# Five fp32 groups in place of six in the first layer of a two-layer field-interaction kernel, with single row loads copied twice

### What is the reference?

```python
B, F, E = (1024, 64, 32); H1, H2 = (64, 64)

def _cin_layer(x0, hidden, W, b, n_fields, h_prev):
    Wr = W.reshape(W.shape[0], n_fields, h_prev)
    z = jnp.einsum('ofh,bef,beh->boe', Wr, x0, hidden) + b[:, None]
    return jax.nn.relu(z)

x0 = jnp.transpose(x, (0, 2, 1))
z1 = _cin_layer(x0, x0, W1, b1, F, F)              # W1: (128, 64*64)
direct1, nxt = (z1[:, :H1, :], z1[:, H1:, :])
hidden1 = jnp.transpose(nxt, (0, 2, 1))
z2 = _cin_layer(x0, hidden1, W2, b2, F, H1)        # W2: (64, 64*64)
out = jnp.concatenate([direct1, z2], axis=1)
return jnp.sum(out, axis=-1)                       # (1024, 128)
```

### What was edited?

Group 5 becomes a split group: ScalarE rounds its four tiles, GpSimd makes their rests, and TensorE takes it like the later groups. VectorE makes all four tiles of groups 3, 4 and 5 (GpSimd's three are dropped) and takes 5 ahead of 6. The coarse rows of groups 2 to 6 are loaded once, to 64 partitions, and ScalarE copies them twice to PSUM, to the lower and the upper 64. TensorE takes group 3's first tile last. The order of some instructions of ScalarE and VectorE changes.

```diff
-WHOLE = 6
+WHOLE = 5
 def vector_order():
-    for q in (*range(WHOLE - 1), WHOLE, WHOLE - 1):
+    for q in range(WHOLE + 2):
         yield 1, q
     yield 2, 0
     yield 2, 1
-    yield 1, WHOLE + 1
+    yield 1, WHOLE + 2
...
-HELPED1 = (3, 4, 5)
+SINGLE = (2, 3, 4, 5, 6)
...
+        def rows_parts(q):
+            return 1 if q in SINGLE else 2
...
# load_coarse
-                for u in range(2):
+                for u in range(rows_parts(q)):
                     sp.dma_start(coarse_rows(q)[F * u:F * u + F], ...
# sync engine's order
             load_fine(1, 2, 2)
+            load_coarse(5)
             load_coarse(6)
-            load_coarse(5)
# GpSimd
-            help1(3)
-            split_weights(0)
-            split_weights(1)
-            help1(4)
-            split_weights(2)
-            split_weights(3)
-            help1(5)
+            for q in range(L1G):
+                split_weights(q)
...
+            for a in range(NA):
+                rest(WHOLE, a)
             for k in range(FIRST_K - 1, LAST_K + 2):
# VectorE
-            for a in range(NA - 1):
+            for a in range(NA):
                 if a == 2:
                     dve.wait_ge(fine_ready[1], fine_count(1))
                 tile1(4, a)
+            dve.wait_ge(copied, copies(seq1(5)))
+            for a in range(NA):
+                tile1(5, a)
             group1(6)
-            dve.wait_ge(copied, copies(seq1(5)))
-            for a in range(NA - 1):
-                tile1(5, a)
+            group2(0)
+            reduce1(0)
+            group2(1)
             dve.wait_ge(diag_hi_made, 1)
             nc.vector.tensor_tensor(diag_r[SQ:2 * SQ, :], ...
-            group2(0)
-            reduce1(0)
-            group2(1)
             group1(7)
# TensorE
-                        for q in range(2 * k, 2 * k + 2):
-                            for a in range(NA):
+                        for q in range(2 * k, min(2 * k + 2, WHOLE)):
+                            for a in (1, 2, 3, 0) if q == L1G - 1 else range(NA):
                                 whole1(q, a)
+                        if q == WHOLE - 1 and WHOLE % 2:
+                            group1(WHOLE)
# ScalarE
-                nc.scalar.activation(coarse_ps[:, s % 2], coarse_rows(q), ACT.Copy).then_inc(copied, 1)
+                if q in SINGLE:
+                    for u in range(2):
+                        cp = nc.scalar.activation(coarse_ps[F * u:F * u + F, s % 2], coarse_rows(q)[0:F], ACT.Copy)
+                    cp.then_inc(copied, 1)
+                else:
+                    nc.scalar.activation(coarse_ps[:, s % 2], coarse_rows(q), ACT.Copy).then_inc(copied, 1)
...
             round_w1(3)
+            copy1(4)
             upper_square(3)
             act.wait_ge(small_loaded, 16)
             square(1)
-            copy1(4)
+            copy1(5)
             copy1(6)
-            copy1(5)
-            read_direct(0)
+            for a in range(NA):
+                round_high(5, a)
             read_hidden(0)
             copy2(0)
+            read_direct(0)
             split_diag()
```

More of the change, by code:

```diff
@@ L196, in cin_program @@
         first_pairs = sem("first_pairs")
-        helped1_made = sem("helped1_made")
         pairs_made = sem("pairs_made")
@@ L243, in xc_count @@
         def xc_count(q):
-            return 32 * (q // XC - (q > max(EARLY)))
+            return sum(rows_parts(k) * 16 for k in range(2, q + 1) if k not in EARLY and (q - k) % XC == 0)
+        def rows_parts(q):
+            return 1 if q in SINGLE else 2
         def coarse_rows(q):
@@ L251, in coarse_ready @@
             if q in EARLY:
-                engine.wait_ge(early_rows[EARLY[q]], 32)
+                engine.wait_ge(early_rows[EARLY[q]], 16 * rows_parts(q))
             else:
@@ L258, in weights @@
             return stage[:, q // 2, :, q % 2, k]
-        def last_tile(q):
-            return NA - 1 - (q in HELPED1)
         def squares_count(c, h):
@@ L310, in load_coarse @@
                     sp.wait_ge(copied, copies(seq1(last)))
-                    if last in HELPED1:
-                        sp.wait_ge(helped1_made, HELPED1.index(last) + 1)
-                for u in range(2):
+                for u in range(rows_parts(q)):
                     sp.dma_start(coarse_rows(q)[F * u:F * u + F], x_rows(xT, 8 * (q % L1G + 1), q // L1G)).then_inc(
@@ L330, in rotate_hidden @@
                         sp.wait_ge(copied, copies(seq1(q)))
-                        sp.wait_ge(helped1_made, HELPED1.index(q) + 1)
                 if last >= 0:
@@ L528, in group1 @@
                 dve.wait_ge(copied, copies(s))
-                if q in (5, 6):
+                if q == 6:
                     dve.wait_ge(tiles1_used, 2 * NA)
@@ L532, in group1 @@
                     dve.wait_ge(tiles1_used, (q - PAIRS1 + 1) * NA)
-                n = NA - (q in HELPED1)
-                nc.vector.tensor_tensor(products1(q)[:, 0:n], x_fine[:, c % FINE, 0:n], spread(s, n),
+                nc.vector.tensor_tensor(products1(q), x_fine[:, c % FINE], spread(s),
                                         ALU.mult).then_inc(pairs_made, 1)
@@ L540, in tile1 @@
                 nc.vector.tensor_tensor(products1(q)[:, a], x_fine[:, c % FINE, a], coarse_ps[:, s % 2],
-                                        ALU.mult).then_inc(pairs_made if a == last_tile(q) else first_pairs, 1)
+                                        ALU.mult).then_inc(pairs_made if a == NA - 1 else first_pairs, 1)
             def group2(g):
@@ L665, in whole1 @@
                     pe.wait_ge(w1_late_summed, a + 1)
-                if a > last_tile(q):
-                    pe.wait_ge(helped1_made, HELPED1.index(q) + 1)
-                elif a == last_tile(q) or q == 3:
+                if a == NA - 1 or q == 3:
                     pe.wait_ge(pairs_made, seq1(q) + 1)
@@ L674, in whole1 @@
                 else:
-                    pe.wait_ge(first_pairs, 3 * (NA - 1) + (NA - 2) * (q - L1G) + a + 1)
+                    pe.wait_ge(first_pairs, (q - 1) * (NA - 1) + a + 1)
                 for h in range(2):
@@ L678, in whole1 @@
                                           products1(q)[:, a, h * HALF:(h + 1) * HALF],
-                                          start=False, stop=(k == L1G - 1 and a == NA - 1))
+                                          start=False, stop=(k == L1G - 1 and a == 0))
                 mm.then_inc(tiles1_used, 1)
@@ L847, in round_high @@
                 t = (q - WHOLE) * NA + a
-                act.wait_ge(pairs_made, seq1(q) + 1)
+                if q == WHOLE and a < NA - 1:
+                    act.wait_ge(first_pairs, (q - 1) * (NA - 1) + a + 1)
+                else:
+                    act.wait_ge(pairs_made, seq1(q) + 1)
                 if q % L1G == L1G - 1 and a == 0:
```

### What did one profiled run look like?

How to read it: one execution, slowest core, us unless ns; L and a number is a source line. 1 busy time by engine, 2 the same in 40 slices (tenths; PEclk the granted TensorE clock), 3 DMA queues, 4 the chain that set the end, 5 groups by cost and what they waited for, 6 DMA issues and landing times.

```text
span 1644.2 us, 19923 instructions
## 1 busy us (share of the span) xinstructions
PE 1635.7 (99%) x7210; PEld 867.7 (53%) x7210; DVE 1565.4 (95%) x467; ACT 1171.8 (71%) x1318; POOL 1555.2 (95%) x706
## 2 busy tenths in 40 slices
PE   9999999999999999999999999999999999999998
PEld 4454555545545555455455555554554555545542
DVE  5999999999999999999999999999999999999977
ACT  2777777677777777777777777777777777677752
POOL 3799999999999999999999999999999999999984
PEclk9999999999999999999999999999999999999999
DMA  9876656766567676567665676756766656766433
GB/s 233 195 184 163 149 139 156 179 154 164 137 152 178 152 163 150 140 167 170 163 149 140 153 179 152 167 142 152 169 160 164 148 141 161 179 154 157 112 79 79
DMA packets 78083, 255.67 MB, mean 155 GB/s; under 512 B 14496, under 2 KB 15648, under 8 KB 77856
## 3 DMA queue, kind: packets, MB, share of 16 engines
q1 hardware_dynamic: 77840, 254.34, 65.4%
q10 hardware_dynamic: 144, 0.07, 0.0%
HBM read 136.38 MB, written 0.52 MB: 83 GB/s over the span
## 4 chain that ended last, share of the span: by engine, by line
PE 95%; DMA 2%; DVE 1%; SPq 1%; ACT 1%; POOL 1%; issue 0%; ACTq 0%
PE z L722 54%; PE z L692 27%; PE z L701 13%; PE z L654 2%; DMA h_coarse<-xT 1%; DMA x_coarse<-xT 1%; POOL low L477 1%; DVE pairs L556 0%; DVE pairs L534 0%; SPq L358 0%; SPq L362 0%; SPq L314 0%; ACT h_base L865 0%; ACT relus L881 0%; ACT high L854 0%
## 5 line engine op out<-in xcount | busy, mean ns | idle before, releaser
L477 POOL TENSOR_TENSOR low<-pairs,high 128x1024 fp32r<-128x1024 f32 x488 | 1156.0, 2390 | 34.2 <-ACT high L854 34.1
L556 DVE TENSOR_TENSOR pairs<-x_fine,coarse_ps 128x3072 f32<-128x3072 f32 (+1 forms) x256 | 977.2, 3858 | 8.8 <-PE z L722 8.6
L722 PE MATMUL z<-pairs,w 128*64 128x512 f32 x4096 | 893.9, 594 | 0.0
L854 ACT ACTIVATE high<-pairs 128x1024 fp32r<-128x1024 f32 x488 | 501.1, 1051 | 275.4 <-DVE pairs L534 176.7
L722 PEld LDWEIGHTS z<-pairs,w 128*64 128x64 f32 x4096 | 288.8, 137 | 572.5 <-issue 571.2
L534 DVE TENSOR_TENSOR pairs<-x_fine,coarse_ps 128x4096 f32<-128x4096 f32 (+1 forms) x123 | 542.0, 4407 | 43.4 <-PE z L701 40.2
L692 PE MATMUL z<-high,w_hi 128*128 128x512 f32 x976 | 380.7, 390 | 0.0
L692 PE MATMUL z<-high,w_lo 128*128 128x512 f32 x976 | 380.5, 390 | 0.0
L493 POOL TENSOR_TENSOR pairs<-x_fine,h_coarse 128x1024 f32<-128x1024 f32 x125 | 298.0, 2384 | 5.9 <-PE z L722 5.9
L844 ACT ACTIVATE coarse_ps<-h_coarse 128x1024 f32<-128x1024 f32 x217 | 220.9, 1018 | 79.7 <-DMA h_coarse<-h_base 66.9
L701 PE MATMUL z<-low,w_hi 128*128 128x512 f32 x976 | 242.1, 390 | 1.6 <-POOL low L477 1.6
(11 more groups left out here) (43 smaller groups left out, 268.2 us busy)
## 6 DMA issues: line engine op xcount, KB each, us to landing
h_coarse<-h_base SPq DMA_DIRECT2D x434, 256.0 KB, 4.4
x_coarse<-xT SPq DMA_DIRECT2D x248, 256.0 KB, 7.0
x_fine<-xT SPq DMA_DIRECT2D x128, 256.0 KB, 7.1
x_fine<-xT SPq DMA_DIRECT2D x64, 512.0 KB, 6.7
pairs<-h_base SPq DMA_DIRECT2D x14, 256.0 KB, 5.1
pairs<-w1t SPq DMA_DIRECT2D x8, 256.0 KB, 10.8
h_coarse<-xT SPq DMA_DIRECT2D x4, 256.0 KB, 17.8
w<-w2t SPq DMA_DIRECT2D x1, 1024.0 KB, 20.6
```

The lines of the kernel that those rows point to most:

```text
L477: nc.gpsimd.tensor_tensor(low1[:, q % PAIRS1, a], pairs1[:, q % PAIRS1, a], high1[:, t % HIGHS].bitcast(fp32), ALU.subtract).then_inc(lo_m ...
L556: nc.vector.tensor_tensor(products2(g)[:, 0:n], x_fine[:, c % FINE, 0:n], spread(s, n), ALU.mult).then_inc(pairs_made, 1)
L722: mm = nc.tensor.matmul(z2[F * h:F * h + F, c % 2], w2[:, NA * b + a, :], products2(g)[:, a, h * HALF:(h + 1) * HALF], start=(b == 0 and a ...
L854: nc.scalar.activation(high1[:, t % HIGHS], pairs1[:, q % PAIRS1, a], ACT.Copy).then_inc(hi_made, 1)
```

### What were the times without the change?

| | |
|---|---|
| median of 3 runs | 1643.35 us (1643.31 to 1644.34) |
| profiled execution, its own time | 1646.0 us |
| its span | 1644.2 us |
| TensorE busy (matmul) | 1635.7 us, 99% |
| VectorE / GpSimd / ScalarE busy | 1565.4 / 1555.2 / 1171.8 us |
| granted TensorE clock, mean | 0.999 |
| page row of second layer's matmuls (L722), 4096 instructions | 893.9 us busy |
| page row of whole groups' matmuls (L677), 96 instructions | 42.0 us busy |
| transfers of coarse rows (L314), 256 KB each | median 7.0 us to landing, 17.8 us for the four of groups 4 and 5 |

### What was predicted before the run?

TensorE was taken to bound the kernel (1635.7 of 1644.2 us busy), but the gain to be VectorE's: group 5's earlier start less two added tiles, group 7 about 2 us earlier, sum about -2.3 us; 1641.0 us, range 1638.8 to 1643.2.

### What happened to the run time?

Change in run time: +0.15%.

The change makes the kernel slower: 1646.58 us (median of 13 runs, 1645.54 to 1648.83) beside 1643.57 us for the kernel before on the same chips (median of 13, 1643.16 to 1648.2). The medians lie 3.0 us apart, 0.18%. The ratio is 1.0015, with a 95% interval of 1.0008 to 1.0022: small, but clear of zero, and not the 2.3 us gain of the forecast, whose range ended at 1643.2 us.

What follows compares the result with a forecast made beforehand.

Steps and rivals of the forecast that it cites:

- TensorE gains 1.5 us by a split group 5: TensorE, first 100 us: a whole group costs 7.0 us, a split one 5.46 us, so group 5 gives back 1.5 us.
- A wait of 1.59 us for GpSimd: TensorE's wait for GpSimd's last rest of group 7, 1.59 us, could go as well.
- a loss of 1.2 us to a lower clock: Behind TensorE's wait for GpSimd, 64 second-layer matmuls took 15.17 us in place of 13.97; this loss could go.
- half a microsecond ahead of one tile of group 3: TensorE stood half a microsecond before group 3's first tile; taking that tile last hides it.
- VectorE's order of work sets the gain, and later nothing is given back: GpSimd has to follow, so the gain is what VectorE gains; later GpSimd's round is shorter than TensorE's, so nothing is lost.
- The rows of group 5 come about 6 us earlier: Some 1.5 MB less ahead of them, about 6 us; minus a second copy of 1.03 us, VectorE starts group 5 near 37.4.
- Group 7 starts about 2 us earlier, near 55 us: On VectorE, group 5's earlier start and two tiles more at 1.18 us leave group 7 about 2 us earlier.
- Two tiles more on VectorE, 2.4 us, are the risk: If rows don't land earlier, VectorE's two tiles (2.4 us) delay group 7 onward: 1645.7 us; chance of slower 0.06.

### Why was the prediction wrong?

A group is four tiles of products, taken in turn by the engines: VectorE makes them, and where the group is split ScalarE rounds them, GpSimd subtracts to get the rests, and TensorE multiplies. Group 7 is a split group of the first layer. Its start on VectorE is the place where the traces are compared.

The changed kernel took 3.0 us more than the kernel before, 1646.58 beside 1643.57 us, where 2.3 us less was forecast. The main cause: one 32 x 128 subtraction on VectorE, both inputs in SBUF, which the change moved from ahead of the second layer's group 0 (GpSimd idle, 0.28 us) to ahead of group 7 (GpSimd at work, 2.03 us). The forecast left this move out of its sum. VectorE's order of work sets when group 7's rests, and all that follows, can start, so the 1.75 us went through to the end. Done by GpSimd instead, in the changed kernel, the time fell from 1646.58 to 1644.14 us; with one input in PSUM it took 0.28 us and the kernel 1645.01 us; moved alone in the kernel before, it raised the time from 1643.6 to 1645.64 us. VectorE's large products have one input in PSUM and show no such wait: the one of group 7, 128 x 4096, took 4.42 us in the changed kernel with GpSimd at work. The Trainium skill, "SBUF — State Buffer", section "Who interferes with whom", says that a VectorE instruction with two SBUF inputs contends with a GpSimd instruction that reads SBUF. The Trainium skill adds in the same page's section "SBUF: two separate sides" that the one of the two that starts first has the shared ports for its whole length. The traces agree: the subtraction ended 0.15 us behind GpSimd's product (56.97 and 56.82 us), and with one SBUF input it didn't wait at all.

The steps of the prediction one by one:

- *TensorE gains 1.5 us by a split group 5.* Right: it went from the start of group 4 to the second layer in 12.55 us, where it had taken 13.93. That gain did not reach the end: TensorE then waited 2.8 us for GpSimd's rests of group 7, 0.9 us for VectorE and 0.5 us for ScalarE. In a second trace of the kernel before, taken near its median, it had waited 0.5 us there in all.
- *A wait of 1.59 us for GpSimd and a loss of 1.2 us to a lower clock are there to be won, and half a microsecond ahead of one tile of group 3.* Wrong. The page of the kernel before, on which the forecast rests, was of an execution with late rows: 1646.0 us where the median is 1643.35. In the second trace (1643.47 us) the last rest of group 7 came in time, the granted clock was 1.00 from 60 to 80 us where it had been 0.91, 64 second-layer matmuls took 14.03 us in place of 15.17, and the 64 matmuls of groups 0 to 3 ran in one stretch of 27.66 us. None of the three terms was there in the execution near the median. Nor is it shown that the wait brought the lower clock: the changed kernel waited 1.21 and 1.60 us at that place, and its granted clock stayed 1.00 from 60 to 80 us. The two numbers that told of the late rows, 1646.0 beside 1643.35, stood in the table and were not used.
- *VectorE's order of work sets the gain, and later nothing is given back.* Right: group 7 starts 2.61 us later than in the second trace of the kernel before, and the span is 2.6 us longer. Behind 101 us both kernels go in rounds of 25.2 us.
- *The rows of group 5 come about 6 us earlier, VectorE starts the group near 37.4 us.* Right in both numbers: ScalarE began to copy them at 33.23 us where it was 38.92, and VectorE started the group near 36.7 us (its last three tiles began at 37.82). But the rows no longer set that start: the two copies were done by 35.3 us, and VectorE was still at its tiles of group 4, for which it had waited 3.27 us until TensorE freed their buffer. Loading the rows twice again put group 7 1.3 us later.
- *Group 7 starts about 2 us earlier, near 55 us.* This is the step that failed, in two terms. The sum left out the moved subtraction, which cost 1.75 us more at its new place, and it counted from 56.87 us, the late start in the first trace, not from the 54.39 us of the second, 2.48 us sooner. Measured was 57.00; with the subtraction off VectorE 55.00, as forecast. But 55.00 against 54.39 is no gain. (The 2 us come out only with one of the two added tiles behind the start of group 5: 40.52 less 37.4, less 1.18, is 1.9 us. The forecast's 2.3 us has 0.3 us more, for which it names no term.)
- *Two tiles more on VectorE, 2.4 us, are the risk.* The forecast took this way to the slower side only if the rows came no earlier. They came earlier, and the kernel was slower all the same. The tiles were a real cost in any case: alone, in the kernel before, they measured 1.8 us in the time and 1.85 us at group 7.

The account at the start of group 7, from the traces: 1.75 us for the subtraction, 1.85 us for VectorE's two tiles, less 1.3 us for the halved loads, is 2.3 us of the 2.61 us. That these three add up, each from its own run, is an estimate. The two traces by themselves give the same 2.6 us in another split: VectorE comes to groups 5 and 6 1.2 us earlier (36.7 in place of 37.92 us), has one tile more there (1.1 us), waits 0.58 and 0.33 us for ScalarE's copies ahead of the second layer's groups 0 and 1, which the kernel before does not, and spends 1.75 us more on the subtraction. That ScalarE's four roundings of group 5, ahead of those copies, make the two short waits was not tried.

The intervals of the single ratios are about 0.07% to 0.1% to either side, 1.2 to 1.6 us, so the shares rest on the places in the traces, and the times agree with them.

### What carries over to other kernels?

Before a small instruction is moved in VectorE's order, look at what GpSimd does at the new place: with both inputs in SBUF the subtraction here lasted until GpSimd's instruction ended, and the profile showed this as a long duration (2.03 us in place of 0.28), not as idle time. With one input in PSUM, or done by GpSimd, it no longer held VectorE up. And where the profiled execution's own time is off the median by as much as the effect that is forecast, its waits may not be those of the usual execution: count from a trace that matches the median.

### What did the runs show of the hardware?

- A 32 x 128 fp32 subtraction on VectorE took 0.28 us with GpSimd idle, and 2.03, 2.17 and 1.98 us (three kernels) where a GpSimd instruction of 2.4 us with SBUF inputs had begun 0.3 to 0.5 us ahead of it. With one input in PSUM it took 0.28 us though GpSimd had begun 0.6 us ahead.
- The same program's rows landed 2.6 us apart in two executions (a copy that waits for them stood at 39.46 and 36.86 us), and nearly all of it went through to the span: 1644.2 and 1641.7 us.
- The granted clock did not fall after every wait of TensorE. With waits of 1.21 and 1.60 us in the changed kernel it stayed 1.00 from 60 to 80 us; in the first trace of the kernel before, behind one wait of 1.59 us, it was 0.91 in that stretch and 64 matmuls of the second layer took 15.17 us in place of 14.03.
